# Sharing the cast of the head probabilities between ScalarE and GpSimd

**Profile.** How to read it: one execution, slowest core, us unless ns; L and a number is a source line. 1 busy time by engine, 2 the same in 40 slices (tenths; PEclk the granted TensorE clock), 3 DMA queues, 4 the chain that set the end, 5 groups by cost and what they waited for, 6 DMA issues and landing times.

```text
span 815.3 us, 13183 instructions; the slowest of 8 cores (811.4 to 815.3 us)
## 1 busy us (share of the span) xinstructions
PE 786.3 (96%) x5498; PEld 507.1 (62%) x5498; DVE 601.4 (74%) x665; ACT 464.0 (57%) x648; POOL 205.3 (25%) x94
## 2 busy tenths in 40 slices
PE   6999999999999999999888899999999999999997
PEld 5544444478444444457466655555688888888885
DVE  5977777788879978676699798988675756574662
ACT  3111111137556887645599634667577876686772
POOL 0000000002999999730077300003310000000000
PEclk9999999999999999999999999999999999999999
DMA  6533333332775222244810000001274467447610
GB/s 180 172 103 104 104 104 103 104 104 62 174 256 162 104 102 96 104 112 128 197 64 2 2 1 1 0 1 53 104 258 147 153 218 243 137 149 248 215 45 14
DMA packets 18060, 94.35 MB, mean 116 GB/s; under 512 B 2384, under 2 KB 2896, under 8 KB 8272
## 3 DMA queue, kind: packets, MB, share of 16 engines
q1 hardware_dynamic: 18000, 93.50, 36.2%
HBM read 89.04 MB, written 0.26 MB: 110 GB/s over the span
## 4 chain that ended last, share of the span: by engine, by line
PE 79%; DVE 7%; ACT 7%; SPq 2%; issue 2%; DMA 1%; DVEq 0%; ACTq 0%
PE psum L1536 25%; PE psum L1538 24%; PE psum L1537 24%; SPq L494 2%; ACT A L722 2%; DVE A L1231 1%; DVE A L1126 1%; PE psum L1561 1%; PE psum L1986 1%; PE psum L1872 1%; PE psum L1784 1%; PE psum L1890 1%; ACT whi L568 1%; ACT S L644 1%; DMA A<-in_x 1%
## 5 line engine op out<-in xcount | busy, mean ns | idle before, releaser
L568 ACT ACTIVATE whi<-raw 128x2048 f16<-128x2048 f32 x52 | 99.2, 1908 | 192.8 <-PE psum L1538 156.0
L1536 PE MATMUL psum<-A,whi 128*128 128x512 f16 (+1 forms) x576 | 204.7, 355 | 2.5 <-DVE wlo L973 0.9
L1538 PE MATMUL psum<-A,wlo 128*128 128x512 f16 (+1 forms) x576 | 204.7, 355 | 0.0
L1537 PE MATMUL psum<-A,whi 128*128 128x512 f16 (+1 forms) x576 | 204.7, 355 | 0.0
L532 POOL TENSOR_TENSOR run_sum<-run_sum,S 128x512 f32<-128x512 f32 x64 | 135.9, 2124 | 205.2 <-DVE A L1082 198.0
L933 DVE SCALAR_TENSOR_TENSOR wlo<-raw,whi 128x2048 f16<-128x2048 f32 x50 | 118.9, 2378 | 55.6 <-ACT whi L568 55.6
L1536 PEld LDWEIGHTS psum<-A,whi 128*128 128x128 f16 x576 | 56.4, 98 | 59.1 <-issue 2.6
L1538 PEld LDWEIGHTS psum<-A,wlo 128*128 128x128 f16 x576 | 56.4, 98 | 54.3
L1537 PEld LDWEIGHTS psum<-A,whi 128*128 128x128 f16 x576 | 56.4, 98 | 53.4
L1536 PE MATMUL psum<-S,whi 128*128 128x256 f16 (+1 forms) x304 | 84.6, 278 | 1.0 <-DVE S L962 1.0
L1537 PE MATMUL psum<-S,whi 128*128 128x256 f16 (+1 forms) x304 | 84.6, 278 | 0.0
(11 more groups left out here) (208 smaller groups left out, 1411.2 us busy)
## 6 DMA issues: line engine op xcount, KB each, us to landing
raw<-in_ctx_stream SPq DMA_DIRECT2D x31, 1024.0 KB, 6.0
raw<-in_first_stream SPq DMA_DIRECT2D x16, 1024.0 KB, 11.5
A<-in_first_stream SPq DMA_DIRECT2D x16, 1024.0 KB, 15.6
S<-in_second_stream SPq DMA_DIRECT2D x8, 1024.0 KB, 6.5
raw<-in_square_stream SPq DMA_DIRECT2D x5, 1024.0 KB, 6.1
S<-in_slot_embeds SPq DMA_DIRECT2D x4, 1024.0 KB, 9.7
S<-A SPq DMA_DIRECT2D x32, 128.0 KB, 2.4
A<-in_x SPq DMA_DIRECT2D x4, 256.0 KB, 6.2
```

The source lines that it names most:

```text
L568: nc.scalar.activation(flat(w[u][0]), raw[u], ACT.Copy, scale=1.0 if n == N_WQ else UP).then_inc(split_hi, 1)
L1536: nc.tensor.matmul(out_, lhs[0], rhs[0], start=start, stop=False)
L1537: nc.tensor.matmul(out_, lhs[0], rhs[1], start=False, stop=False)
L1538: return nc.tensor.matmul(out_, lhs[1], rhs[0], start=False, stop=stop)
```

**Starting point.**

| what | value |
|---|---|
| time, median of 3 runs | 815.8 us (815.65 to 816.16) |
| the profiled execution | 817.12 us, its span on the slowest core 815.3 us (all cores 811.4 to 815.3 us) |
| busy over the span: TensorE, VectorE, ScalarE, GpSimd | 96%, 74%, 57%, 25% |
| from 412 to 454 us, inside the head stage: TensorE, VectorE, ScalarE, GpSimd busy | 36.22, 40.02, 38.93, 30.90 us of 42.00 |
| granted TensorE clock there | 1.00 |
| ScalarE's idle time ahead of its casts (L736) | 5.3 us in 6 gaps, ended by VectorE's decay (L1231) |
| GpSimd's idle time between two subtractions | 0.56 to 1.59 us |
| GpSimd's running sum of the cross attention (L532), 512 columns | 2124 ns each |

**Task.**

```python
qkv = x @ W_attn                                   # x: 512 rows of 512, normed
att = jnp.einsum('bhqd,bhkd->bhqk', q, k) * (1.0 / math.sqrt(hd))   # 16 heads, hd = 32
att = jnp.where(causal, att, -jnp.inf)
att = jax.nn.softmax(att, axis=-1)
att = att * decay_weight_matrix(T)
y = jnp.einsum('bhqk,bhkd->bhqd', att, v)
```

**Patch.** For heads 0 to 14 ScalarE casts the columns 0 to 1023 of a head and GpSimd the columns 1024 to 1279. GpSimd's cast waits for the decay of its head and for the product that last read the buffer; GpSimd then waits for its own cast and for ScalarE's, and subtracts all 1280 columns as before. The last head is cast as before.

```diff
+        head_cast = sem("head_cast")
...
+        ACT_CAST, POOL_CAST = slice(0, 8 * P), slice(8 * P, NB)
...
             for g in range(H - 1):
+                pool.wait_ge(head_decayed, 2 * g + 2)
+                if g >= 2:
+
+                    pool.wait_ge(head_y, g - 1)
+                nc.gpsimd.tensor_copy(prob_16[g % 2][0][:, POOL_CAST], prob_t[g % 2][:, POOL_CAST]).then_inc(head_cast, 1)
+                pool.wait_ge(head_cast, g + 1)
                 pool.wait_ge(head_hi, g + 1)
                 nc.gpsimd.tensor_tensor(prob_16[g % 2][1], prob_t[g % 2], prob_16[g % 2][0],
                                         ALU.subtract).then_inc(head_lo, 1)
...
-                pieces = HEAD_PIECES if g == H - 1 else [slice(0, NB)]
+                pieces = HEAD_PIECES if g == H - 1 else [ACT_CAST]
```

**Predicted.** No engine was taken to bound the head stage alone, but a chain of waits: 7 x 0.21 = 1.5 us saved, against it an almost full GpSimd, left 1.2 us of gain, so 814.6 us, range 813.2 to 816.4 us.

**After the run.** The edit hardly moved the run time (-0.16%).

The kernel became a little faster. Timed in turn with the kernel before, 20 runs each, its median is 815.19 us against 816.25 us; the ratio is 0.9984, with a 95% interval of 0.9977 to 0.9991, which is 1.3 us (0.7 to 1.9). Disturbed runs, in which the cores of one die ran at a lower clock, are left out of the ratio but not of the medians. The profiled execution took 814.92 us, its span on the slowest core is 813.1 us (all cores 810.3 to 813.1).

What follows compares the result with a forecast made beforehand.

Steps and rivals of the forecast that it cites:

- The chain: Head stage: waits run through exponentials, transposes, decay, ScalarE's cast and exponentials two heads on; four heads take 14.0 us.
- The saving of a cast: ScalarE's cast in the head stage: 1280 to 1024 columns at 0.84 ns a column loses 0.21 us each.
- No gain in every head: Head stage: one cast in two heads gives 1.5 us; each head gains, at most 3.2 us, only where ScalarE limits.
- GpSimd almost full: GpSimd in the head stage: cast 0.67, subtraction 2.62, wait about 0.1, so 3.4 us a head against 3.5 now.
- A later low part costs nothing at first: Head stage: a slightly later low part costs nothing at first, as the product reading it is issued two heads later.
- The strongest way to a slower kernel: GpSimd's cast runs at 4.1 ns a column, 1.06 us; 3.8 us a head, about 820 us; chance of slower 0.16.
- VectorE's room, 2.4 us: Head stage: VectorE, busy 40.02 of 42.00 us, allows a gain of 5% of the stage, 2.4 us.
- what is gained in the stage reaches the end of the kernel: After the head stage: the gain should reach the end, as TensorE is on the chain behind the stage; 1.2 us expected.

**Why the prediction was right.**

The cause of the outcome is ScalarE's cast, shortened from 1274 to 1060 ns on a chain that holds one such cast in every two heads. With ScalarE's part alone, where GpSimd cast nothing from the third head on, the kernel took 0.9985 of the time before (0.9976 to 0.9994), against 0.9984 (0.9977 to 0.9991) for the whole change. With GpSimd's part alone, where ScalarE still cast everything, it took 1.0002 of it (0.9994 to 1.0011). The prediction was 814.6 us, a gain of 1.2 us; the gain measured is 1.3 us (0.7 to 1.9). The mechanism was right and one term of the sum was not.

- **The chain: right.** It was said that the time of the head stage is set by a loop over two heads, from exponentials through transposes, decay and cast to the exponentials two heads on. ScalarE's casts start 0.08 us after the decay and the exponentials follow at once. The pace went from 14.0 to 13.59 us for four heads: twice 0.21 us, not four times.
- **The saving of a cast: right.** 0.21 us was worked out from the casts of 1280 and 512 columns of the kernel before; 1274 - 1060 = 214 ns was measured. Seven loops of two heads make 1.5 us, and the stage, from GpSimd's first subtraction to its last, shrank from 49.4 or 49.5 us to 47.9 or 48.0, by 1.5 us.
- **No gain in every head: right as a bound.** ScalarE was busy for 38.93 of 42.00 us, and 3.2 us was named as the most if it were the limit. It was not: it was given 15 x 0.21 us and waits longer for VectorE's decay than before, 6.3 us in all ahead of its casts against 5.4.
- **GpSimd almost full: wrong.** Its cast was sized at 0.67 us by its scaling of float32 in place, 2.6 ns a column, which gave 3.4 us a head and only some 0.1 us of room. The cast measured 0.40 us, the wait on it 0.09 us (426.69 + 0.40 to 427.18) and a head 3.06 us at its closest, so over 0.3 us of room was left at a pace of 3.40 us. The 0.3 us between the 1.5 us of the loop and the 1.2 us of the forecast stood for GpSimd and was not worked out; the stage lost about 0.1 us to GpSimd (47.9 to 48.0 us with its cast, 47.8 to 47.9 without). The clock can't tell a gain of 1.2 us from one of 1.5 us, so the number does not vouch for that step.
- **A later low part costs nothing at first: right for the pace.** With GpSimd's cast done twice, 3.39 us a head on GpSimd, four heads still took 13.58 us. The cost came once, at the end of the stage: 0.3 us, as VectorE's subtraction of the last head ended only after GpSimd's last one.
- **The strongest way to a slower kernel: did not come.** It took the 4.1 ns a column of GpSimd's running sum in the cross attention for the cast, which would be 1.06 us. At 397 ns for 256 columns the cast takes 1.6 ns a column, start included. Nor was 4.1 ns a rate of its own: the 2124 ns for 512 columns are the mean of 64 sums of 1.26 to 3.43 us with a median of 1.41, and the long ones had VectorE in their way, as told at the end.
- **VectorE's room, 2.4 us: about right.** It was the most that the stage could give with VectorE busy all the time. With 512 columns moved the gain was 2.7 us (1.6 to 3.7), the stage 46.8 to 46.9 us, 2.6 us less, and VectorE then set the pace, busy for 40.99 of 41.26 us.

The Trainium skill has, on its page GPSIMD Engine Reference in section 3.1 on elementwise work, 1.03 cycles an element for a body of few operations and about 2.6 cycles with two inputs; at the 1.2 GHz that the page gives for GpSimd these are an estimated 0.86 and 2.2 ns. The cast agrees with the first: from 256 to 512 columns it grew from 397 to 611 ns, 0.84 ns a column, beside some 0.18 us that did not grow. The scaling that the prediction went by does not, at 2.6 ns a column with one input, and the two-input subtraction came out a little under the second, 2.0 ns. By that estimate 256 columns are 0.22 us, nearer to the measured 0.40 us than the 0.67 us of the sum.

That what is gained in the stage reaches the end of the kernel was said in the prediction and not tried apart: the stage lost 1.5 us and the whole run 1.3 us (0.7 to 1.9), which agree.

**What to carry to other kernels.**

Where no engine is full alone, look for the loop in the chain of waits: count how often in one turn of the chain of waits the shortened operation stands, and over how many items that turn goes. Here the cast stood once in two heads, so half of what ScalarE saved showed. Size work that moves to another engine by an operation of its own kind (one input, the same types); where the trace has none, as here, give the term a range, and look at the shortest and the longest of a group before its mean is used as a rate. Then ask whether the reader of the result is waiting; here the product came two heads later, and the engine that got the work could be filled to the last gap without slowing the loop.

**What the runs showed of the hardware.**

- GpSimd's cast from float32 to float16 costs as much a column as ScalarE's: 397 and 611 ns for 256 and 512 columns, 0.84 ns a column; ScalarE 846, 1060 and 1274 ns for 768, 1024 and 1280 columns, 0.84 ns a column as well. That agrees with the 0.833 ns an element that the Trainium skill's page ScalarE: Activation LUTs gives for ScalarE in its section on what a table load costs. On the same GpSimd the scaling of float32 in place took 2.6 ns a column, and the two-input subtraction 2623 ns for 1280 columns, 2.0 ns a column, each with its start included. Why the scaling is so much dearer than the cast was not tried.
- Beside VectorE's decay and minima, which read PSUM, GpSimd's work disturbed nothing: with up to 3.39 us of it a head GpSimd's subtraction stayed at 2.62 to 2.63 us, the pieces of the decay at 684 to 689 and 947 to 950 ns on each run's slowest core, and the pace of four heads at 13.58 us.
- Where VectorE's operation reads two tensors of SBUF, the memory on the chip, as these subtractions and sums of GpSimd's do, the two engines ran as if they took turns. VectorE's subtraction of the last head's first 512 columns starts while GpSimd's last subtraction runs. On all eight cores in all six traces it ended 0.54 to 0.56 us after that one, with an overlap of 0.84 to 1.26 us, and so took 1.39 to 1.81 us.
- It holds the other way round. In the cross attention of the kernel before (slowest core) GpSimd adds 512 columns 64 times. The 15 sums that met no such VectorE operation took 1.26 to 1.28 us, and so did 17 of the 18 during which one started later. The 31 that started while one was running took 1.5 to 3.4 us and ended 1.1 us after it. One more, 3.43 us, started 4 ns before one. Here, then, the engine that came second finished a fixed time after the first, whatever the overlap; what holds it up is not shown. A mean over both kinds of sums is the rate of neither.
